# Second stage of the FFN matrix: both row parities accumulated in one bank, with a copy in between, and the phases of the blocks interleaved

## The diff under test

TensorE now accumulates even and odd rows of a block in one bank for y = 0 and one for y = 1, so that the four blocks take eight banks and none is used twice. Once the even rows are in, ScalarE copies both banks to `vc[at % 2]`; then the odd rows are added on top, and the bank holds the sum of both. VectorE makes the difference as twice the copy less the bank (two operations of 512 columns, in place), and then the four outputs with four additions and subtractions of 512 columns; ScalarE makes a second copy, `vb`, of the bank with y = 1 (512 columns, in `sc_second_sine`). The even half of a block (`pe_second(pe, 0, at)`) and the odd half of an earlier one alternate on TensorE, and ScalarE's copies are put among its other work accordingly. Before the last part of the FFN there are 4 unread products in place of 12, and the mask is loaded later. The diff, with the hunks on semaphores and buffers shortened:

```diff
+        m_vx = sem("m_vx")
+        m_vb = sem("m_vb")
...
-        smask = E0(nc.sbuf_tensor("smask", [128, 128], F32))
...
+            vb, = tensors(S1, ["vb"], 512, F32)
+        smask = tensors(S0, ["smask"], 512, F32)[0][:, 0:128]
+
+        with contextlib.ExitStack() as S1:
...
         wQX, wQY = tensors(S0, ["wQX", "wQY"], 8192, F16)
 
         with contextlib.ExitStack() as S1:
-            vt, = tensors(S1, ["vt"], 2048, F32)
-            vc, = tensors(S1, ["vc"], 1024, F32)
+            vt, vc0, vc1 = tensors(S1, ["vt", "vc0", "vc1"], 1024, F32)
         pT3 = tensors(S0, ["pT30", "pT31"], 2048, F16)
         pT1 += tensors(S0, ["pT12"], 2048, F16)
 
         R = R01 + [R2, R3] + R47 + R89
         gX, gY, uX, uY = [gX0, gX1], [gY0, gY1], [uX0, uX1], [uY0, uY1]
+        vc = [vc0, vc1]
 
         def turned(k, g):
             return pT3[g % 2] if k == 3 else pT1[2 if g == 2 else g % 2]
...
                 dst, src = qT[:, 2048 * j:2048 * (j + 1)], tq[g % 4][:, :]
             else:
                 if k == 1 and g == 2:
-                    sy.wait_ge(m_vt, 8)
+                    sy.wait_ge(m_mf, 16)
                 elif g >= 2:
                     sy.wait_ge(m_f[k], 2 * (g - 2) + 2)
                 dst, src = turned(k, g)[:, :], (tk[j] if k == 1 else tk3[j])[:, :]
...
                 sy_spectrum(sy, t)
                 if t == 1:
                     sy_table(sy, 1)
-            sy.dma_start(smask[:, :], d_mask.ap()).then_inc(m_dsm, 16)
             sy.wait_ge(m_tu, 2)
             sy.wait_ge(m_tv, 2)
             for g in range(2):
...
             sy.wait_ge(m_v, 4)
             sy_wq(sy, 3, wqB, 0)
             sy_turn(sy, 1, 2)
+            sy.dma_start(smask[:, :], d_mask.ap()).then_inc(m_dsm, 16)
             sy_turn(sy, 1, 3)
             sy_turn(sy, 2, 0)
             sy_turn(sy, 2, 1)
...
         def unit_bank(item):
             return ps_P[:, 0:512] if item == ("f", 1, 1, 1) else ps_D[UPOS[item] % 3]
 
+        def pe_second(pe, x, at):
+            if x:
+                pe.wait_ge(m_vc, at + 1)
+            else:
+                pe.wait_ge(m_uy, 10 + 2 * at)
+            for y in range(2):
+                b = bank(2 * at + y)
+                for r in range(4 * y, 4 * y + 4):
+                    a0 = 512 * r + 128 * at
+                    pe.matmul(b, uX[x][:, a0:a0 + 128], tU[:, 512 * r:512 * (r + 1)],
+                              start=(x == 0 and r == 4 * y), stop=False, skip_group_check=True)
+                    last = pe.matmul(b, uY[x][:, a0:a0 + 128], tV[:, 512 * r:512 * (r + 1)],
+                                     start=False, stop=(r == 4 * y + 3), skip_group_check=True)
+            last.then_inc((m_vx, m_v)[x], 1)
+
         def pe_bank(pe, item):
 
             n = UPOS[item]
...
                             if step == 3:
                                 last.then_inc(m_u, 1)
 
-            for at in range(4):
-                if at == 0:
-                    pe.wait_ge(m_uy, 12)
-                if at >= 2:
-                    pe.wait_ge(m_vt, 2 * (at - 1))
-                for n, x, y in ((0, 0, 0), (2, 0, 1), (1, 1, 0), (3, 1, 1)):
-                    b = bank(4 * (at % 2) + n)
-                    if at == 0 and n == 1:
-                        pe.wait_ge(m_ux, 16)
-                        pe.wait_ge(m_uy, 16)
-                        pe.wait_ge(m_ones, 1)
-                        pe.wait_ge(m_gq, 8)
-                        pe.matmul(ps_all[:, 3584:3592], s_ones[:, :], gq[:, 0:8], start=True,
-                                  stop=True).then_inc(m_nm, 1)
-                    if at == 3 and n == 0:
-                        pe.wait_ge(m_qq, 8)
-                        pe.matmul(ps_all[:, 3584:3592], s_ones[:, :], gq[:, 8:16], start=True,
-                                  stop=True).then_inc(m_nm, 1)
-                    if at % 2 and n == 3:
-                        pe.wait_ge(m_nv, (at + 1) // 2)
-                    for r in range(4 * y, 4 * y + 4):
-                        a0 = 512 * r + 128 * at
-                        pe.matmul(b, uX[x][:, a0:a0 + 128], tU[:, 512 * r:512 * (r + 1)],
-                                  start=(r == 4 * y), stop=False)
-                        last = pe.matmul(b, uY[x][:, a0:a0 + 128], tV[:, 512 * r:512 * (r + 1)],
-                                         start=False, stop=(r == 4 * y + 3))
-                last.then_inc(m_v, 1)
-
-            pe.wait_ge(m_vt, 6)
-            pe.wait_ge(m_dsm, 16)
+            pe_second(pe, 0, 0)
+            pe_second(pe, 0, 1)
+            pe.wait_ge(m_ux, 16)
+            pe.wait_ge(m_uy, 16)
+            pe.wait_ge(m_ones, 1)
+            pe.wait_ge(m_gq, 8)
+            pe.matmul(ps_all[:, 3584:3592], s_ones[:, :], gq[:, 0:8], start=True,
+                      stop=True).then_inc(m_nm, 1)
+            pe_second(pe, 1, 0)
+            pe_second(pe, 0, 2)
+            pe_second(pe, 1, 1)
+            pe.wait_ge(m_nv, 1)
+            pe_second(pe, 0, 3)
+            pe_second(pe, 1, 2)
+            pe.wait_ge(m_qq, 8)
+            pe.wait_ge(m_vt, 1)
+            pe.wait_ge(m_mf, 2)
+            pe.matmul(ps_all[:, 0:8], s_ones[:, :], gq[:, 8:16], start=True,
+                      stop=True).then_inc(m_nm, 1)
+            pe_second(pe, 1, 3)
+            pe.wait_ge(m_nv, 2)
             pe.wait_ge(m_mx, 4)
             pe.wait_ge(m_my, 4)
             for g in range(2):
...
             for g in range(2):
                 for h in range(2):
                     pe_ffn_part(pe, g, h, (2, 6), False, False)
-            pe.wait_ge(m_vt, 8)
-            pe_unread(pe, ps_P[:, 512:1024], 12)
+            pe.wait_ge(m_mf, 12)
+            pe_unread(pe, ps_P[:, 512:1024], 4)
             pe.wait_ge(m_mx, 8)
             pe.wait_ge(m_my, 8)
             for g in range(2):
...
                 pe_query(pe, P, 2)
                 if P:
                     pe_state(pe, a)
+                else:
+                    pe.wait_ge(m_dsm, 16)
                 pe_scores(pe, a, 0)
                 if P:
                     pe_scores(pe, b, 0)
...
                           scale=SPL - 1.0).then_inc(m_gx, 1)
             if i:
                 se.wait_ge(m_gq, i)
-            se.activation(vc[:, :], gf[:, 1024 * n:1024 * (n + 1)], AF.Square,
+            se.activation(vc[0][:, :], gf[:, 1024 * n:1024 * (n + 1)], AF.Square,
                           accum_out=gq[:, i:i + 1]).then_inc(m_gq, 1)
 
         def sc_first(se, i):
...
                           AF.Square, accum_out=gq[:, 8 + i:9 + i]).then_inc(m_qq, 1)
 
         def sc_second(se, at):
+            se.wait_ge(m_vx, at + 1)
+            if at >= 2:
+                se.wait_ge(m_mf, 4 * (at - 1))
+            else:
+                se.wait_ge(m_gq, 8)
+            se.copy(vc[at % 2][:, :], ps_all[:, 1024 * at:1024 * at + 1024]).then_inc(m_vc, 1)
+
+        def sc_second_sine(se, at):
             se.wait_ge(m_v, at + 1)
             if at:
                 se.wait_ge(m_vt, 2 * at)
-            else:
-                se.wait_ge(m_gq, 8)
-            b0 = 2048 * (at % 2)
-            se.copy(vc[:, :], ps_all[:, b0 + 1024:b0 + 2048]).then_inc(m_vc, 1)
+                se.wait_ge(m_mf, 4 * at - 2)
+            se.copy(vb[:, :], bank(2 * at + 1)).then_inc(m_vb, 1)
 
         def sc_ffn_weight(se, at):
             se.wait_ge(m_sc[0], 6)
             for n in range(2):
                 ab = at + 4 * n
-                se.wait_ge(m_mf, 2 * at + n + 1)
-                se.activation(wMX[:, 1024 * ab:1024 * (ab + 1)], (mst, vt)[n][:, 1024 * n:1024 * n + 1024],
+                se.wait_ge(m_mf, 4 * at + 2 * n + 2)
+                se.activation(wMX[:, 1024 * ab:1024 * (ab + 1)], (mst, vt)[n][:, :],
                               AF.Copy, scale=sc_(0, 2)).then_inc(m_mx, 1)
 
         def qw_part(half, i):
...
                 sc_first(se, i)
             for j in range(1, 4):
                 sc_square(se, 0, j)
+            sc_second(se, 0)
             sc_norm(se, 1, 0)
             sc_planes(se, 1, 0)
+            sc_second(se, 1)
             sc_norm(se, 1, 1)
-            sc_second(se, 0)
             sc_planes(se, 1, 1)
+            sc_second_sine(se, 0)
             sc_ffn_weight(se, 0)
-            sc_second(se, 1)
+            sc_second(se, 2)
+            sc_second_sine(se, 1)
             for j in range(4):
                 sc_square(se, 1, j)
+            sc_second(se, 3)
             sc_ffn_weight(se, 1)
-            sc_second(se, 2)
+            sc_second_sine(se, 2)
             sc_norm(se, 1, 2)
             sc_planes(se, 1, 2)
+            sc_second_sine(se, 3)
             sc_ffn_weight(se, 2)
-            sc_second(se, 3)
             sc_norm(se, 1, 3)
             sc_planes(se, 1, 3)
             sc_ffn_weight(se, 3)
...
                                     op0=ALU.mult, op1=ALU.subtract).then_inc(m_uy, 1)
 
         def ve_second(ve, at):
-            b0 = 2048 * (at % 2)
```

(31 more changed lines are left out.)

## The program it belongs to

```python
def _layernorm(x, axis=-1, eps=1e-5):
    m = jnp.mean(x, axis=axis, keepdims=True)
    v = jnp.var(x, axis=axis, keepdims=True)
    return (x - m) / jnp.sqrt(v + eps)
...
        q = (hidden_states @ queries_weight).reshape(B, N, H, hd).transpose(0, 2, 1, 3)
        ...
        pre_attn = jnp.tril(jnp.einsum('bhnd,bhdm->bhnm', q, k))
        attn = jnp.einsum('bhnm,bhmd->bhnd', pre_attn, v)
...
        w = jax.lax.complex(w_freq_real, w_freq_imag)
        x_freq = jnp.fft.fft(x, axis=-1)
        y_freq = jnp.einsum('bnd,do->bno', x_freq, w)
        y = jnp.real(jnp.fft.ifft(y_freq, axis=-1))
        return y + bias
...
    x = x + 0.5 * _L0_ffn_ref(_layernorm(x, axis=-1), L0_ffn_w_freq_real, L0_ffn_w_freq_imag, L0_ffn_bias)
    x = x + _L0_attn_ref(_layernorm(x, axis=-1), L0_attn_queries_weight)
    x = x + 0.5 * _L0_ffn_ref(_layernorm(x, axis=-1), L0_ffn_w_freq_real, L0_ffn_w_freq_imag, L0_ffn_bias)
```

## Baseline

| what | before |
|---|---|
| median of 3 runs | 896.39 us (895.74 to 1015.24) |
| the profiled execution's own time | 895.89 us |
| its span, core 1 of 8 | 894.4 us (892.6 to 894.4 over the cores) |
| PE busy | 856.0 us (96%), x7943 |
| DVE busy | 766.3 us (86%), x981 |
| ACT busy | 356.8 us (40%), x421 |
| POOL busy | 280.7 us (31%), x328 |
| chain that ended last, by engine | PE 78%; DVE 8%; issue 5%; ACT 3%; DMA 3% |
| 89 to 97 us: PE, DVE, ACT busy | 7.58, 7.63, 5.65 of 8.00 us, granted clock 1.00 |
| 97 to 108 us: PE, DVE, ACT busy | 10.42, 10.64, 8.37 of 11.00 us, granted clock 1.00 |
| 108 to 125 us: PE, DVE, ACT busy | 16.53, 16.24, 10.89 of 17.00 us, granted clock 1.00 |
| 200 to 300 us: PE, DVE, ACT busy | 99.78, 88.15, 36.45 of 100.00 us, granted clock 1.00 |

### Profiler output for the unedited kernel

One profiled execution on the slowest core, in us unless ns is written; L12 is line 12 of the kernel. 1 busy time (PEld: TensorE's weight loads), 2 busy tenths in 40 slices (PEclk: granted clock), 3 DMA queues, 4 the chain that ended last, 5 costly groups with the idle time before them and its releaser, 6 DMA issues.

```text
span 894.4 us, 21438 instructions; the slowest of 8 cores (892.6 to 894.4 us)
## 1 busy us (share of the span) xinstructions
PE 856.0 (96%) x7943; PEld 560.7 (63%) x7943; DVE 766.3 (86%) x981; ACT 356.8 (40%) x421; POOL 280.7 (31%) x328
## 2 busy tenths in 40 slices
PE   0889999999999999999999999999999999999998
PEld 0668456665757575756667575757566665767754
DVE  3988998898988989797988888897979898878884
ACT  4676765642433242433424333424333242424320
POOL 1225614342333141423333232414233342311321
PEclk9989999999999999999999999999999999999999
DMA  8857756525638382736465473928364645531614
GB/s 258 271 156 151 204 110 151 93 51 105 133 76 161 71 155 61 145 80 128 81 123 110 81 158 71 166 49 149 84 128 85 122 98 95 96 71 31 137 49 141
DMA packets 214119, 104.74 MB, mean 117 GB/s; under 512 B 201217, under 2 KB 201601, under 8 KB 212993
## 3 DMA queue, kind: packets, MB, share of 16 engines
q1 hardware_dynamic: 214016, 103.37, 54.0%
q10 hardware_dynamic: 2, 0.02, 0.0%
HBM read 36.26 MB, written 16.78 MB: 59 GB/s over the span
## 4 chain that ended last, share of the span: by engine, by line
PE 78%; DVE 8%; issue 5%; ACT 3%; DMA 3%; POOL 1%; SPq 0%; DVEq 0%; ACTq 0%; POOLq 0%
PE ps_D L567 43%; PE ps_D L614 22%; PE ps_Q L682 3%; PE ps_Q L671 3%; PE ps_P L636 3%; DMA wst<-wf 2%; PE ps_S L651 2%; DVE bnst L1122 1%; DMA R<-x 1%; PE ps_all L706 1%; PE ps_Q L636 1%; DVE R L1153 1%; PE ps_all L708 1%; PE ps_D L581 1%; ACT nb L870 1%
## 5 line engine op out<-in xcount | busy, mean ns | idle before, releaser
L451 POOL TENSOR_TENSOR R<-R,sbias 128x1024 f32<-128x1024 f32 x64 | 157.9, 2467 | 239.9 <-DVE sp L1184 118.1
L567 PE MATMUL ps_D<-wMX,pT 128*128 128x512 f16 x976 | 230.9, 379 | 0.5 <-DVE R L1153 0.5
L567 PE MATMUL ps_D<-wMY,pT 128*128 128x512 f16 x976 | 230.6, 379 | 0.0
L567 PEld LDWEIGHTS ps_D<-wMY,pT 128*128 128x128 f16 x976 | 95.5, 98 | 115.1
L567 PEld LDWEIGHTS ps_D<-wMX,pT 128*128 128x128 f16 x976 | 90.6, 98 | 101.0 <-issue 1.9
L614 PE MATMUL ps_D<-qT,wQX 128*128 128x256 f16 x1024 | 132.9, 273 | 0.0
L614 PE MATMUL ps_D<-qT,wQY 128*128 128x256 f16 x1024 | 132.7, 273 | 0.0
L1122 DVE BATCH_NORM_STATS2 bnst<-R 128x6 f32<-128x512 f32 x188 | 121.5, 679 | 4.5 <-DMA R<-x 1.5
L902 ACT ACTIVATE sp<-sc 128x1024 f16<-128x1024 f32 x64 | 67.6, 1057 | 141.9 <-DVE sc L1176 137.2
L1146 DVE SCALAR_TENSOR_TENSOR tk<-tk,nb 128x1024 f16<-128x1024 f16 x64 | 80.5, 1258 | 38.7 <-ACT tk L885 38.7
L420 POOL TENSOR_SCALAR rstd<-mv 128x1 f32<-128x1 f32 x94 | 23.5, 250 | 277.2 <-DVE mv L1128 275.1
(11 more groups left out here) (120 smaller groups left out, 938.9 us busy)
## 6 DMA issues: line engine op xcount, KB each, us to landing
R<-x SPq DMA_DIRECT2D x32, 512.0 KB, 6.7
out<-R SPq DMA_DIRECT2D x31, 512.0 KB, 2.9
wst<-wf SPq DMA_DIRECT2D x8, 1024.0 KB, 19.9
wqA<-wq SPq DMA_DIRECT2D x12, 512.0 KB, 8.2
tst<-tab SPq DMA_DIRECT2D x2, 1024.0 KB, 17.4
wqB<-wq SPq DMA_DIRECT2D x4, 512.0 KB, 7.5
pT<-tk SPq DMA_TRANSPOSE x65, 5.0
sbias<-bias SPq DMA_DIRECT2D x1, 512.0 KB, 15.1
```

The costliest lines, as they stand in the source:

```text
L451: gp.tensor_tensor(r[:, :], r[:, :], sbias[:, :], op=ALU.add).then_inc(m_b[k], 1)
L567: last = pe.matmul(out[:, :], t[:, 1024 * v + 128 * kb:1024 * v + 128 * kb + 128], w[:, 1024 * kb + 512 * h:1024 * kb + 512 * (h + 1)], st ...
```

## A guess before measuring

VectorE was taken to set the pace from 63 to 108 us; cheaper additions (up to 3.9 us), less delays through ScalarE, left block 3 about 0.9 us earlier: 896.4 - 0.9 = 895.5 us, range 892.8 to 898.4.

## On the chip

About level: a run takes 0.43% more time than it did.

| what | before | changed |
|---|---|---|
| time, comparable runs | 895.7 us | 899.6 us (899.08 to 900.19) |
| ratio of changed to before | | 1.0043, 95% interval 1.003 to 1.0057 |
| core 3: span | 893.8 us | 897.8 us |
| DVE instructions, busy (page of the slowest core) | x981, 766.3 us | x989, 768.9 us |
| PE instructions | x7943 | x7935 |

The kernel is slower by 0.43%, 3.9 us, where 0.9 us less was forecast. The 899.6 us are the ratio times the 895.7 us of the kernel before. In some executions of either kernel, the profiled one of the changed kernel among them, two or more cores got a lower clock; these runs are not in the times, and the rows are from core 3, which was not touched (mean clock 0.994). Core 3 of the changed kernel reaches this part of the program 0.47 us late (first `rstd` at 67.91 us, before 67.44 us), which has to be taken off a comparison of starts.

What follows compares the result with a forecast made beforehand.

Steps and rivals of the forecast that it cites:

- Six operations cost 3.7 us a block, not 5.0: VectorE's additions per block: six of 512 columns at 0.62 us each, 1.3 us less a block, 3.9 us over blocks 1 to 3.
- The scales come 0.9 us later through ScalarE's early copy: Block 1's copy ahead of the second normalization delays GpSimd's scales, awaited by the first wMX, by 0.9 us; block 0 gains nothing.
- Block 1 falls behind, since ScalarE's copy for block 3 has to wait for block 1's additions: Squares pushed back about 1.5 us, block 3's copy behind them; block 1's wMX near 89.1, not 87.28; about 1.6 us behind.
- Block 2 pays 0.5 us for the second copy: Block 2 wins back 1.3 us, but its scaling behind block 3's second copy (`vb`) costs 0.5: 0.8 us behind.
- What is won or lost at the last `wMY` comes through to the end: Block 3 ends about 0.9 us earlier; FFN, query weights and all that follows shift by that, VectorE and TensorE being full.
- The strongest way to slower: Two ScalarE orders cost one more VectorE wait in block 3, TensorE idles longer before the last FFN part: 898.5 us; no separate chance.

Runs made afterwards that it cites:

- the kernel without the collision: The changed kernel with vc = 2*vc - vb reading the bank in PSUM in place of its SBUF copy vb; 893.2 us, 0.9975 of before.
- the kernel before with its bias additions moved: The kernel before, GpSimd's three bias additions let go after the next block's second addition from PSUM, not at the block's wMY write; 901.8 us, 1.0071 of before.

## Looking back

### Why the prediction was wrong

The main cause of the 3.9 us is an operation of VectorE with two SBUF inputs (`vc = 2*vc - vb`) that the change put into the time in which GpSimd adds the bias to early tokens. It took 2.3 to 2.6 us, not 0.69, in three of the four blocks, 5.4 us more in all. TensorE then waited 4.6 us for the last block, of which 1.7 us comes from eight unread products that the change left out (12 of them took 2.75 us before, the 4 left take 1.03 us); after the wait its clock was at half (1.2 GHz), and 16 matmuls cost 1.5 us more. With the bank in PSUM as its input in place of the copy the kernel took 893.2 us, 2.2 us less than before and 6.1 us less than the change as made; with the bias additions of three token groups left out, and both inputs in SBUF as in the change, it took 892.6 us.

- **Six operations cost 3.7 us a block, not 5.0: right as a price, wrong where it was used.** In the kernel with the PSUM operand block 1 took 3.68 us (82.99 to 86.67). In the kernel as changed the six took 5.3, 5.6 and 5.6 us in blocks 1 to 3. The price of 0.62 us came from an operation that reads PSUM and one SBUF tensor, and was put on one that reads two SBUF tensors beside a working GpSimd. This is the step that failed: no term asked what GpSimd does in that moment, though the bias additions were in the timeline. The prediction saw VectorE's operations getting shorter, but not that the ones left over change place against GpSimd's. The Trainium skill, "SBUF — State Buffer", section "Who interferes with whom", states this as a rule: a VectorE instruction with two SBUF inputs contends with a GpSimd instruction that reads SBUF, not with one that only writes it. The runs agree on both counts: with three bias additions left out the operation fell from up to 2.60 to 0.69 us, and in the kernel before, VectorE's `vt` at 103.04 us took its usual 1.23 us although GpSimd's `memset` ran until 103.6 us.
- **The scales come 0.9 us later through ScalarE's early copy: the delay came, and was made up before `wMX`.** `wMX` of block 0 began at 79.08 us, before at 78.67 us, and these 0.41 us are less than the 0.47 us by which this core came later to the stage. The copy did delay the normalization (the `rstd` ahead of the scales began at 74.32 us, before at 72.93 us, 0.9 us later without the 0.47 us), but three of GpSimd's small scale operations, which took 1.17, 0.20 and 1.17 us next to VectorE's two-input operations of 1.23 us, now took 0.41, 0.61 and 0.20 us next to shorter ones. That reads as the same contention from GpSimd's side; no run tries it alone.
- **Block 1 falls behind, since ScalarE's copy for block 3 has to wait for block 1's additions: right in kind.** In the changed kernel the copy waited 2.24 us and VectorE 1.72 us in turn, mostly as the additions themselves were late; with the PSUM operand the copy waited 0.45 us and `wMX` began at 87.67 us, where 89.1 was forecast. ScalarE's part was overrated, and the kernel without the collision gained 2.2 us, not 0.9; some 0.9 us of this were won only behind the second stage, as told two points below.
- **Block 2 pays 0.5 us for the second copy: right.** VectorE waited 0.64 us for `wMX` there, 0.50 us with the PSUM operand.
- **What is won or lost at the last `wMY` comes through to the end: right in the main, with 0.9 us that no term had.** On core 3 the last `wMY` was 3.35 us late beyond the 0.47 us, and the clock added 1.5 us, 5.3 us in all; around 120 us VectorE's instructions start 4.9 us later than before. The one at 189.29 us in the kernel before starts 4.92 us later, the one at 194.74 us 4.63, the one at 809.84 us 4.31, and the span is 4.0 us longer, so about 0.9 us are won back in small steps, while no VectorE operation from 150 us on is shorter by more than 0.06 us. The kernels with the PSUM operand and without the bias additions show the same steps; the kernel before with its bias additions moved does not. What makes them stays open.
- **The strongest way to slower, one more wait for ScalarE and a longer idle TensorE, 898.5 us: the idle TensorE was there, the reason was another,** and the cost was larger. That TensorE's clock would drop in the wait was no term of it. With 18 more unread matmuls in the wait the clock stayed at full speed and the kernel took 898.0 us, 1.3 us less than the change as made. "TensorE: Matmul & The Clock Gate" in the Trainium skill, section "Part 1: The HAM clock gate (the "warmup" mystery)", says that the throttled state is the default and activity releases it; the trace agrees, with 0.50 granted from 112 to 114 us, after 4.6 us without a matmul, 0.71 from 114 to 116 us with the matmuls back, and 1.00 from 116 us on.

### What to carry to other kernels

When a change reorders VectorE's work, write down for each of its operations whether both tensor inputs are in SBUF, and lay GpSimd's reading operations beside it in time; an operation that is off the critical path there can stop the one on it. Where a value exists both in PSUM and as a copy in SBUF, reading it from PSUM can be worth more than the count of operations saved: here one operand was worth 6.1 us and the two operations of 512 columns saved in each block gave 2.2 us at most. If an identical instruction has two durations in one trace, look first at what runs beside the long one.

### What the runs showed of the hardware

- A stopped VectorE operation is booked with its whole waiting time: 2.60 us for 0.69 us of work, without idle time before it. It does almost none of its work before GpSimd ends, since it ends 0.54 to 0.55 us behind it each time; the operation of 1024 columns, 1.23 us long by itself, ends 1.09 us behind it.
- Both sides stop: GpSimd's addition of 2.36 us is booked with 3.20 or 3.38 us where a VectorE operation with two SBUF inputs was under way when it began.
- TensorE's clock is not decided by the wait alone: after the same wait of 2.2 us, in one execution, it lay at 0.55 to 0.80 from 108 to 110 us on cores 0, 1, 2 and 7 and stayed at 1.00 on cores 3, 4, 5 and 6.
